# Placing the p products, the transposes of x and the own-chunk products of a recurrent attention kernel

### Which function is being tuned?

```python
xn = layernorm(x)
q = rms_norm(xn @ Wq.T per head) * qk_gain;  k = rms_norm(xn @ Wk.T);  v = xn @ Wv.T
g = sigmoid(xn @ Wg.T + bg)
attn = softmax(tril(q @ k.T / sqrt(128)))         # inside a chunk of 64
y_in = attn @ v
kv = k.T @ v                                      # of a chunk
gamma = exp(sum(log(g)))                          # of a chunk
y_cross = q @ state;  state = state * gamma + kv  # chunk by chunk
s = (y_in + y_cross) @ Wo.T
r = sigmoid(xr @ W_r.T);  k2 = square(relu(xk @ W_k.T))   # xr, xk: mixes of xn and xn shifted by a token
out = x + s * silu(r * (k2 @ W_v.T))
```

### What does the change do?

The eight p products go 2, 1, 1, 4 over tiles 0 to 3. The banks PJ alternate by the number of the job and not by the number of the head. x of the sequence after next is handled where x of the next one was: its statistics at the end of tile 0, its normalization in tile 2, its transposes (into MI instead of BK0) in tile 3, with its low part made from PSUM at the end of tile 3; the second sequence is prepared ahead of the loop. The own-chunk products are two VectorE instructions over eight heads instead of four over four heads. The addition of the residual moves from VectorE to GpSimd. Cut to its core:

```diff
+        P_HEADS = ((0, 1), (2,), (3,), (4, 5, 6, 7))
+        P_JOBS = ((4, 6), (4,), (4,), (4, 5, 8, 9))
+        V_JOBS = ((5, 7), (5, 6), (5, 6), (6, 7))
...
 # PE
-                    product(first_job + i, PJ[h % 2], [(a_hi[:, cols], xT_hi[par][:, :]),
+                    product(first_job + i, PJ[(first_job + i) % 2], [(a_hi[:, cols], xT_hi[par][:, :]),
...
+                    if j == NT - 1 and s + 2 < NSEQ:
+                        xT_stage(s + 2, par)
+                    make_p(0)
+                    if j == 0:
+                        make_v(0)
+                        factorsT_stage(1, g + 2)
+                        increment(s, j, 0)
+                        k_stage(s)
+                        make_p(1)
+                        make_v(1)
+                        increment(s, j, 1)
+                    elif j < NT - 1:
+                        cross(s, j, 0)
+                        factorsT_stage((j + 1) % 2, g + 2)
+                        cross(s, j, 1)
+                        make_v(0)
+                        increment(s, j, 0)
+                        make_v(1)
+                        if j == 2 and not last_s:
+                            gate_stage(s + 1)
+                        increment(s, j, 1)
+                    elif nxt:
+                        cross(s, j, 0)
+                        factorsT_stage((j + 1) % 2, g + 2)
+                        make_p(1)
+                        make_v(0)
+                        cross(s, j, 1)
+                        make_v(1)
+                        make_p(2)
+                        make_p(3)
...
 # ACT
-                    if j == 0 and not last_s:
-                        norm_stage(s + 1)
+                    if j == 1 and s + 2 < NSEQ:
+                        norm_stage(s + 2)
...
-                        if not last_s:
-                            xn_stage(s + 1, 1 - par)
+                        if j == 2 and s + 2 < NSEQ:
+                            xn_stage(s + 2, par)
...
 # DVE
-                dve.tensor_tensor(xT_lo[par][:, :], xT[par][:, 1:1 + T], xT_hi[par][:, :].bitcast(F32),
+                dve.tensor_tensor(xT_lo[par][:, :], MI[:, :], xT_hi[par][:, :].bitcast(F32),
...
-                    for half in range(2):
-                        dve.wait_ge(scores_filled, g * 2 + half + 1)
-                        hs = slice(half * HB, (half + 1) * HB)
-                        dve.tensor_tensor(own[b][0:CH, hs, :], SCh[0:CH, hs, 0:CH], kr[0:CH, hs, 0:CH], ALU.mult)
-                        last = dve.tensor_tensor(own[b][CH:P, hs, :], SCh[CH:P, hs, CH:P], kr[CH:P, hs, CH:P],
-                                                 ALU.mult)
+                    dve.wait_ge(scores_filled, g * 2 + 2)
+                    dve.tensor_tensor(own[b][0:CH, :, :], SCh[0:CH, :, 0:CH], kr[0:CH, :, 0:CH], ALU.mult)
+                    last = dve.tensor_tensor(own[b][CH:P, :, :], SCh[CH:P, :, CH:P], kr[CH:P, :, CH:P], ALU.mult)
...
-                    if j == 0 and not first:
-                        dve.wait_ge(sg_ready, s)
-                        dve.wait_ge(residual_in, s * 16)
-                        dve.tensor_tensor(y_flat, sg[:, :], y_flat, ALU.add)\
-                            .then_inc(y_ready, 1)
+                    if j == 0 and s + 2 < NSEQ:
+                        norm_stats(s + 2)
...
+                        if s + 2 < NSEQ:
+                            xlo_stage(s + 2, par)
...
 # POOL, called in tile 0 ahead of r_sig
+            def y_stage(s):
+                pool.wait_ge(sg_ready, s + 1)
+                pool.wait_ge(residual_in, (s + 1) * 16)
+                pool.tensor_tensor(y_flat, sg[:, :], y_flat, ALU.add).then_inc(y_ready, 1)
```

More of the change, by code:

```diff
@@ L243, in need, with v_job @@
                 eng.wait_ge(s, n)
+        P_HEADS = ((0, 1), (2,), (3,), (4, 5, 6, 7))
+        P_JOBS = ((4, 6), (4,), (4,), (4, 5, 8, 9))
+        V_JOBS = ((5, 7), (5, 6), (5, 6), (6, 7))
         def job(s, j, k):
[L250 to L259, removed]
+            starts = (0, 8, 15, 22) if s < NSEQ - 1 else (0, 6, 12)
+            return H + 6 + s * 32 + starts[j] + k
+        def v_job(s, j, half):
+            return job(s, j, V_JOBS[j][half] if s < NSEQ - 1 else 4 + half)
         def turn_banks(g):
@@ L269, in v_jobs @@
             if j > 0:
-                return job(s, j - 1, v_at(s, j - 1)) + 2
+                return v_job(s, j - 1, 1) + 1
             if s == 0:
                 return H + 6
-            return job(s - 1, NT - 1, v_at(s - 1, NT - 1)) + 2
-        def p_heads(j, i):
-            return ((j - 2) * HB + i,)
+            return v_job(s - 1, NT - 1, 1) + 1
         def sequences(run):
@@ L323, in run @@
             def run(s, par, last):
-                spread_factors(1, s * NT + 2)
                 if s + 2 < NSEQ:
@@ L328, in run @@
                         .then_inc(x_in[par], 16)
+                spread_factors(1, s * NT + 2)
                 if s > 0:
@@ L387, in xT_stage @@
                 pe.wait_ge(xn_ready, s + 1)
+                if s > 1:
+                    pe.wait_ge(decay_ready, s)
                 for j in range(NT):
-                    last = pe.transpose(xT_bank(s)[:, j * P:(j + 1) * P], xn[par][:, j, :], ident[:, :])
+                    last = pe.transpose(MI[:, j * P:(j + 1) * P], xn[par][:, j, :], ident[:, :])
                 last.then_inc(xT_filled, 1)
             def z_stage(s, par):
-                pe.wait_ge(xhi_ready, s + 1)
+                pe.wait_ge(xlo_ready, s + 1)
+                need(pe, ffn_ready, s)
                 for j in range(NT):
@@ L408, in r_stage @@
                     pe.wait_ge(factorsT_ready, 1)
+                if s + 1 < NSEQ:
+                    pe.wait_ge(xlo_ready, s + 2)
                 for j in range(NT):
@@ L444, in project @@
                     cols = slice(k * BANK, (k + 1) * BANK)
-                    product(first_job + i, PJ[k % 2], [(xT_hi[par][:, t], w_hi[:, cols]),
+                    product(first_job + i, PJ[(first_job + i) % 2], [(xT_hi[par][:, t], w_hi[:, cols]),
                                                        (xT_hi[par][:, t], w_lo[:, cols]),
@@ L489, in increment @@
                     pe.wait_ge(factorsT_ready, s * NT + j + 2)
-                elif j == 1 and s + 1 < NSEQ:
-                    pe.wait_ge(xhi_ready, s + 2)
                 pe.wait_ge(vlo_ready, s * 6 + 2 * j + half + 1)
@@ L534, in _ @@
             pe.wait_ge(masks_ready, 4)
+            pe.wait_ge(factorsT_ready, 1)
+            xT_stage(1, 1)
             def run(s, par, last_s):
@@ L579, in run @@
                         attend(s, par, j - 1)
-                    makes_p = j >= 2 and not last_s
                     if j == 0:
                         r_stage(s)
-                    if j == 1 and not last_s:
-                        pe.wait_ge(state_ready, s * 6 + 1)
-                        xT_stage(s + 1, 1 - par)
-                    for half in range(2):
[L587 to L606, removed]
-                            gate_stage(s + 1)
-                        p_stage(s + 1, 1 - par, p_heads(j, 3), job(s, j, p_at(3)))
+                    if j == NT - 1 and s + 2 < NSEQ:
+                        xT_stage(s + 2, par)
@@ new lines, in make_p, with make_v @@
+                    def make_p(i):
+                        if not last_s:
+                            p_stage(s + 1, 1 - par, P_HEADS[j][i:i + 1], job(s, j, P_JOBS[j][i]))
+                    def make_v(half):
+                        if nxt:
+                            project(np_, nj, v_job(s, j, half), (4 + half,))
+                    make_p(0)
[15 more added lines that the diff above has]
+                        if j == 2 and not last_s:
+                            gate_stage(s + 1)
+                        increment(s, j, 1)
[8 more added lines that the diff above has]
+                        make_p(3)
+                    else:
+                        cross(s, j, 0)
+                        cross(s, j, 1)
@@ L629, in xn_stage @@
                 act.wait_ge(shift_ready, s + 1)
+                need(act, xnlo_ready, s - 1)
+                need(act, xT_filled, s - 1)
                 for j in range(NT):
@@ L640, in xT_stage @@
                 act.wait_ge(xT_filled, s + 1)
-                act.activation(xT[par][:, 1:1 + T], xT_bank(s)[:, :], ACT.Copy).then_inc(xT_ready, 1)
-                act.activation(xT_hi[par][:, :], xT_bank(s)[:, :], ACT.Copy).then_inc(xhi_ready, 1)
+                act.activation(xT[par][:, 1:1 + T], MI[:, :], ACT.Copy).then_inc(xT_ready, 1)
+                act.activation(xT_hi[par][:, :], MI[:, :], ACT.Copy).then_inc(xhi_ready, 1)
             def xn_hi_stage(s, par):
@@ L695, in p_stage @@
                     act.wait_ge(proj_filled, first_job + i + 1)
-                    act.activation(p_raw[par][:, h, :], PJ[h % 2][:, :], ACT.Copy).then_inc(proj_read, 1)
+                    act.activation(p_raw[par][:, h, :], PJ[(first_job + i) % 2][:, :], ACT.Copy).then_inc(proj_read, 1)
```

(79 more changed lines are left out.)

3 lines of the change are left out of this document (removed).

### What did one profiled run look like?

How to read it: one execution, slowest core, us unless ns; L and a number is a source line. 1 busy time by engine, 2 the same in 40 slices (tenths; PEclk the granted TensorE clock), 3 DMA queues, 4 the chain that set the end, 5 groups by cost and what they waited for, 6 DMA issues and landing times.

```text
span 969.6 us, 17944 instructions
## 1 busy us (share of the span) xinstructions
PE 916.9 (95%) x5820; PEld 777.4 (80%) x5820; DVE 863.8 (89%) x1378; ACT 741.1 (76%) x3105; POOL 602.6 (62%) x511
## 2 busy tenths in 40 slices
PE   6899999999999999999999999999999999999996
PEld 5588787888888788787887888888887887878885
DVE  5798998989989898998989989899898989989896
ACT  5777878788787877778788787887878778787771
POOL 1485666757567485665757567485674856567583
PEclk9999999999999999999999999999999999999998
DMA  4212313213222222313213222122313213122131
GB/s 117 101 54 88 121 45 121 89 45 121 88 78 88 89 77 88 114 53 110 98 46 120 67 98 88 64 102 88 109 56 110 75 69 121 48 107 88 45 110 55
DMA packets 41004, 83.67 MB, mean 86 GB/s; under 512 B 3528, under 2 KB 32592, under 8 KB 32720
## 3 DMA queue, kind: packets, MB, share of 16 engines
q1 hardware_dynamic: 40912, 82.53, 24.1%
HBM read 77.80 MB, written 4.72 MB: 85 GB/s over the span
## 4 chain that ended last, share of the span: by engine, by line
PE 55%; DVE 27%; ACT 11%; issue 4%; POOL 2%; DMA 1%; POOLq 0%; ACTq 0%; DVEq 0%
PE PJ L429 25%; PE OUT L472 9%; PE SC L573 7%; PE OUT L480 6%; DVE r_sig L871 5%; PE SC L460 5%; ACT vp L715 3%; POOL att L1147 2%; ACT xn L631 2%; DVE p_q L968 2%; DVE own L1010 2%; DVE total L1017 2%; DVE woT L920 2%; ACT wqk_in L701 2%; DVE own L998 1%
## 5 line engine op out<-in xcount | busy, mean ns | idle before, releaser
L701 ACT ACTIVATE wqk_in<-PJ 128x128 f32<-128x128 f32 x1008 | 266.1, 293 | 13.4 <-PE PJ L429 11.9
L701 ACT ACTIVATION_READ_ACCUMULATOR wqk_in<-PJ 128x1 f32 x1008 | 225.8, 225 | 0.0
L1147 POOL TENSOR_TENSOR att<-own,inv_total 64x512 f32<-64x512 f32 x64 | 94.9, 1483 | 184.6 <-DVE inv_total L1019 184.6
L429 PE MATMUL PJ<-w_hi,xT_hi 128*128 128x512 f32 x384 | 180.2, 469 | 13.9 <-ACT vp L715 12.9
L429 PE MATMUL PJ<-w_lo,xT_hi 128*128 128x512 f32 x384 | 151.7, 395 | 0.0
L429 PE MATMUL PJ<-w_hi,xT_lo 128*128 128x512 f32 x384 | 151.6, 395 | 0.0
L1114 POOL TENSOR_TENSOR wo_in<-p_q,q_decay 128x512 f32<-128x512 f32 x96 | 123.2, 1301 | 32.7 <-DVE p_q L968 32.7
L1125 POOL TENSOR_TENSOR v_lo<-wv_in,v_hi 128x512 fp32r<-128x512 f32 x96 | 123.5, 1307 | 18.8 <-ACT v_hi L653 18.8
L1104 POOL TENSOR_TENSOR wv_in<-vp,v_scale 128x512 f32<-128x512 f32 x96 | 125.3, 1324 | 11.1 <-ACT vp L715 7.4
L968 DVE TENSOR_TENSOR p_q<-p_raw,factors 128x512 f32<-128x512 f32 x128 | 117.7, 960 | 15.9 <-DMA factors<-factors_hbm 13.0
L472 PEld LDWEIGHTS OUT<-vp,attT 128*128 128x128 f32 x1024 | 125.2, 193 | 6.6 <-DVE sg L1052 1.2
(11 more groups left out here) (155 smaller groups left out, 1934.8 us busy)
## 6 DMA issues: line engine op xcount, KB each, us to landing
factors<-factors_hbm SPq DMA_DIRECT2D x64, 1024.0 KB, 4.6
xs<-in_x SPq DMA_DIRECT2D x16, 256.0 KB, 4.8
y<-in_x SPq DMA_DIRECT2D x16, 256.0 KB, 2.8
out<-y SPq DMA_DIRECT2D x15, 256.0 KB, 2.3
factors_hbm<-factorsT SPq DMA_DIRECT2D x64, 8.0 KB, 1.3
wqk_in<-in_Wq SPq DMA_DIRECT2D x1, 512.0 KB, 4.5
wqk_in<-in_Wk SPq DMA_DIRECT2D x1, 512.0 KB, 4.4
wo_in<-in_Wo SPq DMA_DIRECT2D x1, 512.0 KB, 5.0
```

The source lines that it names most:

```text
L429: last = pe.matmul(pb[:, :], lhsT, rhs, start=(i == 0), stop=(i == len(hi_lo_pairs) - 1))
L701: last = act.activation(dst[:, k * HB + i, 0:D], PJ[k % 2][:, i * D:(i + 1) * D], ACT.Square, accum_out=ssq[b][:, k * HB + i:k * HB + i + 1])
L1147: pool.tensor_tensor(att[b][CH:P, :, CH:P], own[b][CH:P, :, :], inv_total[b][CH:P, :].rearrange("p (h o) -> p h o", o=1) .broadcast_to([CH ...
```

### What were the times without the change?

| | before |
|---|---|
| median of 3 runs | 970.99 us (969.94 to 971.6) |
| the profiled execution, its span | 971.35 us, 969.6 us |
| TensorE matmul busy | 916.9 us (95%) |
| VectorE busy | 863.8 us (89%) |
| ScalarE busy | 741.1 us (76%) |
| GpSimd busy | 602.6 us (62%) |
| chain that ended last | PE 55%, DVE 27%, ACT 11%, issue 4%, POOL 2% |
| granted TensorE clock | 0.996 |

### What was predicted before the run?

It took TensorE's work as fixed and its idle time, about 3.3 us per sequence, as what could be won. A net 1.2 to 1.5 us per sequence, about 20 over 15, less about 2 ahead of the loop, gave 953 us (940 to 966).

### Faster or slower?

New time over old: 1.0522, so slower.

The kernel after the change takes 1022.12 us (1021.23 to 1023.8), against 971.3 us before in the same session. The ratio is 1.0522, 95% interval 1.0497 to 1.0548.

A forecast was written before the change was run, and what follows sets the result against it.

The forecast's parts named there:

- The softmax chain in tiles 0 and 1 stays about as long.: Tiles 0 and 1, VectorE and ScalarE: 0.27, 0.5 and 0.6 us leave the chain, about 1.3 us of statistics come in.
- Joining the own-chunk products shortens the chain by 0.27 us per tile.: VectorE's softmax chain: four instructions of 0.40 and 0.43 us become two of about 0.695 us, 0.27 us less per tile.
- TensorE's idle time is 3.3 us per sequence, 2.3 of it in tiles 0 and 1.: TensorE's waits: about 3.3 us per sequence to be won, some 50 us in all, about 2.3 us in tiles 0 and 1.
- TensorE waits in tiles 0 and 1, so products fit in there.: Tiles 0 and 1: three p products of 0.70 us, 2.1 us together, move from tile 2 into time in which TensorE waited.
- Tile 2 has 2.1 us less of TensorE and gets shorter, less 0.5 us of new wait.: Tile 2: 2.1 us less TensorE work, then its softmax chain of about 7.5 us limits, with 0.5 us of new wait.
- Preparing the second sequence ahead of the loop costs about 2 us.: Ahead of the loop: preparing the second sequence there costs about 2 us, once.
- The low part read from PSUM relieves VectorE of 0.8 us per sequence.: VectorE: reading the low part from PSUM saves it about 0.8 us per sequence.
- The way to a slower kernel that I named: ScalarE holds banks PJ in tile 0, VectorE's order delays state and p_q: 0.3 us net loss per sequence, 976 us; slower 0.08.

### Why was the prediction wrong?

The prediction was 953 us, 18 us faster; the kernel takes 1022.1 us, 51 us slower. The main cause: the change moved the statistics of x (1.3 us of VectorE, and on ScalarE a logarithm and an exponential) out of tile 0 to a place behind its softmax, in the chain from there to the softmax of tile 1. Before, VectorE did them ahead of the own-chunk products of tile 0, while TensorE made the scores (statistics from 505.03 us, own-chunk products from 507.07). After, ScalarE waits for them before it takes the squares of tile 1, so TensorE waits 1.4 us for a bank, and the scores and softmax of tile 1 come later. A tile is measured here from one turn of att on TensorE to the next; tile 1 took 16.27 us for 14.36. With the gate matmul moved behind the second increment the kernel took 1013.8 us; with the statistics also put back it took 994.9 us and tile 1 14.8 us. That is 19 of the 51 us, the largest part that was isolated. The sequence in which no statistics are made, the fifteenth, shows it within the kernel after: its tile 1 took 14.83 us.

The old place was cheap and not free. The chain of waits of tile 0 ran through the statistics before the change too. With two p products in tile 0, which fill TensorE there, the tile took 13.74 us with the statistics in it and without them; with the products and the statistics put back, and the own-chunk products again by halves of the heads, it took 13.63 us, and 13.05 us in the fifteenth sequence, which makes none. So the old place costs 0 to 0.6 us per sequence and the new one 1.45 us; with the products put back alone it is 2.3 us (tile 1 took 16.27 us, and 13.97 in the fifteenth sequence). In the kernel before itself this was not measured.

- "The softmax chain in tiles 0 and 1 stays about as long." This step failed. I set 1.3 us of statistics against 1.4 us that leave (0.27 by joining, 0.5 of exponential, 0.6 of residual), as if all of it lay on one chain. I did not ask what the statistics had run beside, nor where ScalarE's part went. Tile 1 grew by 1.91 us. With ScalarE's part alone moved behind the first squares tile 1 fell from 16.27 to 15.11 us.
- "Joining the own-chunk products shortens the chain by 0.27 us per tile." The durations were right (1.36 us for 1.65), the sign on the path was not. Before, they were made by halves of the heads, and the first half is done while TensorE still makes the second half's scores; joined, all 1.36 us come behind the last score. VectorE's idle time before these instructions grew from 4.4 to 66.8 us, and with the halves put back tile 1 took 15.8 us for 16.27 in 10 of 14 sequences. In tile 2, where VectorE comes to the scores late, the joined pair was shorter (1.36 us for 1.70), but with the halves put back that tile took 16.6 us as well.
- "TensorE's idle time is 3.3 us per sequence, 2.3 of it in tiles 0 and 1." This was read too high. By the busy times of the four tiles TensorE was idle for 2.1 us of a sequence of 58.5 us, 0.9 us each in tiles 0 and 1; another 11.9 us lie ahead of the first turn of att (35.14 us busy in 46.99) and were not there to be won. So the products had 1.8 us to fit into and not 2.3.
- "TensorE waits in tiles 0 and 1, so products fit in there." Against the kernel before, tile 0 took two products more, 1.4 us of work, for 0.06 us of time. But the rest of the change had made tile 0 shorter: with the products put back alone it took 13.07 us for 13.73, so they cost 0.66 us there. In tile 1 of the fifteenth sequence one product cost 0.86 us (14.83 for 13.97). With the products put back alone the kernel still took 1020.5 us, as ten stretches at half clock (six before) ate the gain; a sequence without a stretch took 60.26 us for 61.01.
- "Tile 2 has 2.1 us less of TensorE and gets shorter, less 0.5 us of new wait." This failed: it took 16.58 us for 16.53, with 14.19 us of TensorE's work for 16.34. I counted 7.5 us of softmax from the last score. It took 8.0 us (569.56 to 577.61 us), and VectorE starts it about 2 us after the last score (505.56 and 507.48 us in one sequence), because the sigmoid of the FFN (an addition of 1.5 us and a reciprocal of 1.75 us) comes first, behind the gate's z, which waits for a product that TensorE makes behind the attention. From turn to turn that chain is 16.58 us now (turn at 561.18 us, att of GpSimd from 576.13 for 1.48, turn at 577.76). Before it would have ended after 15.84 us (turn at 587.41 us, att there at 603.11), 0.7 us ahead of TensorE. Of the 0.7 us by which it grew, the mask addition made 0.75, z's negation and the sigmoid's addition together 0.7, and the joined products and the subtraction took 0.35 each off. The mask addition grew beside a GpSimd instruction that had met the subtraction before; for z and the sigmoid the cause is not shown. So the 2.15 us that left tile 2 gave nothing, and the gate matmul, now two products and one increment earlier in the order, waited 2.3 us in each sequence.
- That wait by itself cost nothing: with the gate later, the wait was split in 1.6 and 0.8 us and tile 2 took as long. What cost was the clock. Behind the wait TensorE was granted half clock for about 3 us in six of 15 tiles 2, and with the wait split in two none of them had it: 1013.8 for 1022.1 us, 8 us. The Trainium skill, in "TensorE: Matmul & The Clock Gate", section "HAM oscillation — how this bites in real kernels", tells of a wait that comes back with each round and lets the clock fall again each time; the trace agrees in kind, with six stretches at 0.50 in the loop, but not every wait of the same 2.3 us brought one.
- "Preparing the second sequence ahead of the loop costs about 2 us." The mechanism was right, the size was not: TensorE waited 5.5 us for xn, the clock then was 0.50 for 4.0 us (37.75 to 41.75), and the first turn of att came at 53.11 us for 46.99, 6.1 us.
- "The low part read from PSUM relieves VectorE of 0.8 us per sequence." This held: 0.69 us on average for 1.47, with one of the two inputs in PSUM in place of both in SBUF.
- The way to a slower kernel that I named, ScalarE's copies of p holding the banks, was not what happened. TensorE's wait for copies of v went to nothing, and its new wait is for the squares.

The account of the 51 us, from runs that undid one thing after another: 8 us of half clock, 19 us for the place of the statistics, 12 us for the joined own-chunk products and the spread of the p products together (994.9 to 982.6 us), 10 us left, of which 6 ahead of the loop. The 2 us short of 51 are the kernel before, which took 971.3, 973.0 and 972.6 us in three sessions.

The 12 us lie mostly in tile 1, which fell from 14.8 to 13.9 us, and they do not divide into two fixed parts. In the fifteenth sequence tile 1 took 14.83 us with both as changed, 14.33 with the halves back, 13.97 with the products back and 13.91 with both back. Joining costs 0.5 us where the products are spread and almost nothing where they are not; the spread costs 0.9 us beside the joined products and 0.4 beside the halves. Against that, tile 2 took 16.9 us for 16.6 with all three things put back. Apart from that 0.3 us and from the clock, none of these runs shows a gain from the spread. What is left, x prepared a sequence ahead and the residual on GpSimd, was not undone one by one.

### What carries over to other kernels?

Before a step is moved off one place, ask what it ran beside there: work beside another engine's stretch can be nearly free (0 to 0.6 us here), and the same work behind the last result of a serial chain costs most of its length, and that of each engine that waits for it (1.45 us here). Before work is moved out of a stage in which TensorE is 99% busy, follow the other engines' chain from one fixed event to the same event of the next stage; if it is as long as TensorE's work, nothing is won, and the idle time that comes instead can lower the clock. And joining two instructions into one shortens a chain only where nothing could have started on half of the input: it lost 0.5 us in tile 1, where VectorE waited for the scores, and changed nothing in tile 2, where it came late to them (16.6 us either way). A part of the loop in which a step is missing (here the fifteenth sequence, with no statistics) is an experiment that every trace already holds.

### What did the runs show of the hardware?

Half clock came behind waits of 2.0 to 2.3 us but not behind each of them: 6 of 15 gate waits in the kernel after, 8 of 15 with the own-chunk products by halves, 11 of 15 with the wait for the squares gone, 10 of 14 behind the wait of 2.05 us with the products put back. Once it came at shorter waits, 0.98 us for a copy of v and 1.27 us for att with three matmuls in between; the same pair (0.95 and 1.27, 0.83 and 1.26 us) brought none in two other sequences. With the gate wait split in 1.6 and 0.8 us it didn't come in any full sequence. Each stretch was about 3 us long. So the 1.2 us per sequence that tile 1 gained with ScalarE's part behind the first squares were mostly lost to it (1016.1 us where 1001 to 1005 were expected).

VectorE's additions of the mask took 0.92 us on average after the change and 0.72 us before. Timeline of VectorE and GpSimd in one tile 2 after:

```profile
570.92 1.44 DVE L1035 TENSOR_TENSOR own<-own,mask 128x512 f32<-128x512 f32 x1
...
570.77 2.49 POOL L1172 TENSOR_TENSOR woT<-woT,decay 128x512 f32<-128x512 f32 x2 [1.77 <-PE OUT L481]
```

The addition that takes 0.69 us alone takes 1.44 us beside GpSimd's decay of the state. Before, GpSimd began that at 597.70 us in its tile 2, after the mask (596.80 to 597.49 us), and met the subtraction instead (1.04 us). The Trainium skill, "SBUF — State Buffer", section "SBUF: two separate sides", says that VectorE with two SBUF inputs and GpSimd take turns at a shared pair of ports, and that the one that comes second waits; the trace agrees in that the two overlap and VectorE's instruction grows by 0.75 us.
